# Reordered first loads, later slot scatters, and gathered x of the expert blocks transposed on TensorE

### What does this kernel compute?

```
xn = layernorm(x)                                  # 1024 wide
h = gelu(layernorm(xn @ r1_w + r1_b) * ln_g + ln_b)  # router, 512 wide
p = softmax((h @ r2_w + r2_b) / temp + route_bias)   # 6 experts
probs = p where p is among the 2 largest, else 0
eo[e] = act_e(xn @ W1[e] + b1[e]) @ W2[e] + b2[e]    # gelu if e even, silu if odd
y = x + sum_e probs[e] * eo[e] + relu(xn @ fW1 + fb1) @ fW2 + fb2
```

### What was edited?

Four parts. (1) In the first chunk, GpSimd's queue issues the x of chunk 1 behind the W1 group of f = 20 and not f = 4, and the router weights and the FFN bias between W1 and W2; the transposes of chunk 1 and the router's first product stand behind the whole first `up`; the raw x of tiles 0 and 1 stays in `yb` as residual and is not loaded again. (2) Router steps of chunks 0 and 1 stand later among the matmuls of the first `down` and the second `up`. (3) The scatters of slots are issued after the wait for the transposed x of the next chunk. (4) In the expert stage the gathered x has four buffers, is transposed on TensorE between the second and third group of the block before, into the two PSUM banks of the down product, and evicted by VectorE into two buffers of transposed x; the DMA transposes are gone, and gathers run up to four blocks ahead.

```diff
-E_XT = (36864, 38912, 81920, 83968, 86016, 88064)
-NXT = 6
+E_XT = (36864, 38912)
+E_XG = (81920, 83968)
+NXG = 4
-W1G = [(0, 2), (2, 2), (4, 4), (8, 4), ...]
+W1G = [(0, 2), (2, 2), (4, 2), (6, 2), (8, 4), ...]
...
 # TensorE: up(c), down_first
-                    if c == 0 and f in (14, 16, 18, 20):
-                        turn_x(4 + (f - 14) // 2)
-                    if c == 0 and f == 24:
-                        for i in range(4):
-                            router_h(0, i)
+                    if c == 1 and f in (1, 2):
+                        turn_hg(1, f - 1)
+                    if c == 1 and f == 4:
+                        logits(1)
-                    if f == 3:
+                    if f == 9:
                         turn_hg(0, 0)
-                    if f == 5:
+                    if f == 13:
                         turn_hg(0, 1)
-                    if f == 8:
+                    if f == 15:
                         logits(0)
-                    if f == 17:
+                    if f == 23:
                         ranks(0)
-                    if f == 20:
+                    if f == 26:
                         router_h(1, 0)
                         router_h(1, 1)
...
+            def turn_xg(b, ps0, ps1):
+                t.wait_ge(g_xg[b % NXG], 32 * (b // NXG + 1))
+                if b == 0:
+                    t.wait_ge(v_tb, 2)
+                elif b == 1:
+                    t.wait_ge(v_y, 62)
+                elif b >= 3:
+                    t.wait_ge(v_o, 4 * (b - 2))
+                for i, ps in ((0, ps0), (1, ps1)):
+                    for k in range(KD):
+                        mm = t.transpose(turned(ps)[:, k * 128:(k + 1) * 128], xgv(b, i)[:, k * 128:(k + 1) * 128],
+                                         idB[:, 0:128])
+                    mm.then_inc(s_xg, 1)
             def e_upper(b):
-                t.wait_ge(g_xt[b % NXT], 32 * (b // NXT + 1))
+                t.wait_ge(v_xg, 2 * b + 2)
                 for q in range(6):
+                    if q == 2 and b + 1 < NB:
+                        turn_xg(b + 1, ED[0], ED[1])
...
             def e_down(b):
+                    if j == 0 and b + 2 < NB:
+                        t.wait_ge(v_xg, 2 * b + 6)
...
             up(0)
+            for i in range(4):
+                turn_x(4 + i)
+            for i in range(4):
+                router_h(0, i)
             down_first()
...
 # VectorE
+            def xg_evict(b, ps0, ps1):
+                dst = big[:, E_XT[b % 2]:E_XT[b % 2] + 2048].rearrange("p (k s) -> p k s", k=KD)
+                for i, ps in ((0, ps0), (1, ps1)):
+                    v.wait_ge(s_xg, 2 * b + i + 1)
+                    ...
+                    v.tensor_copy(dst[:, :, i * 128:(i + 1) * 128],
+                                  turned(ps).rearrange("p (k s) -> p k s", k=KD)).then_inc(v_xg, 1)
...
             for b in range(1, NB):
+                if b + 1 < NB:
+                    xg_evict(b + 1, ED[0], ED[1])
                 e_b2(b - 1, 0)
...
 # SyncE
-            for b in range(2, NB):
-                turn_xg(b)
...
 # GpSimd
             def get_x(b):
-                if b >= 2:
-                    g.wait_ge(g_xt[(b - 2) % NXT], 32 * ((b - 2) // NXT + 1))
+                if b >= NXG:
+                    g.wait_ge(s_xg, 2 * (b - NXG + 1))
+                elif b >= 2:
+                    g.wait_ge(s_dn, 8 * NCH)
...
             for gi, (f0, n) in enumerate(W1G):
                 get_ffn(O_W1, dF1, f0, n, d_w1[gi])
-                if f0 == 4:
+                if f0 == 20:
                     for i in range(4):
                         g.dma_start(xraw(4 + i), dx_[(4 + i) * 128:(5 + i) * 128, :]).then_inc(d_x1[i], 16)
-                if f0 == 16:
-                    g.dma_start(r1buf[:, :] ...
-                    g.dma_start(r2buf[:, :], dR2[:, :]).then_inc(d_r, 16)
+            g.dma_start(r1buf[:, :] ...
+            g.dma_start(r2buf[:, :], dR2[:, :]).then_inc(d_r, 16)
+            g.dma_start(fb2[:, :], dFb2[:, :]).then_inc(d_fb, 16)
             for gi, (f0, n) in enumerate(W2G):
-                if gi == 7:
-                    g.dma_start(fb2[:, :], dFb2[:, :]).then_inc(d_fb, 16)
-                    g.wait_ge(v_xn, 8)
+                if f0 == 16:
+                    g.wait_ge(s_px, 4)
+                    g.wait_ge(d_xs0, 80)
+                if f0 == 20:
+                    g.wait_ge(v_xn, 8)
+                if f0 == 28:
+                    g.wait_ge(s_px, 8)
+                    g.wait_ge(d_xs1, 64)
                 get_ffn(O_W2, dF2, f0, n, d_w2[gi])
...
-            scatter_slots(0)
             for c in range(1, NCH):
                 if c < NCH - 1:
-                    scatter_slots(c)
                     g.wait_ge(d_xt[0], 32 * c)
                     g.wait_ge(d_xt[1], 32 * c)
+                    if c == 1:
+                        scatter_slots(0)
+                    scatter_slots(c)
                     cast_piece(n)
```

More of the change, by code:

```diff
@@ L46 @@
 E_OUT = 73728
-O_X1 = O_W2 + 24 * 1024
+O_XR = O_W2 + 20 * 1024
+O_X0 = O_W2 + 16 * 1024
+O_X1 = O_W2 + 28 * 1024
 RSQRT_SEED = 1597463007.0
 CASTS = 96
-W1G = [(0, 2), (2, 2), (4, 4), (8, 4), (12, 4), (16, 4), (20, 4), (24, 4), (28, 4)]
+W1G = [(0, 2), (2, 2), (4, 2), (6, 2), (8, 4), (12, 4), (16, 4), (20, 4), (24, 4), (28, 4)]
 W2G = [(0, 2), (2, 2), (4, 4), (8, 4), (12, 4), (16, 4), (20, 4), (24, 4), (28, 4)]
@@ L143, in build @@
         s_tt = sem("table_transposed")
+        s_xg = sem("gathered_x_transposed_on_pe")
         e_up = sem("expert_up_done")
@@ L170, in build @@
         v_tb = sem("table_evicted")
+        v_xg = sem("gathered_x_transposes_evicted")
         v_bb = sem("expert_bias_done")
@@ L199, in build @@
         g_prm = [sem(f"expert_params_loaded{i}") for i in range(3)]
-        g_xg = [sem("x_even_gathered"), sem("x_odd_gathered")]
-        g_xt = [sem(f"xT_landed{i}") for i in range(NXT)]
+        g_xg = [sem(f"x_gathered{i}") for i in range(NXG)]
         g_sc = [sem("out_first_added"), sem("out_second_added")]
@@ L227, in xraw @@
             if g < 4 or g >= 8:
-                b = yb if g in (2, 3) else xin
+                b = yb if g < 2 else xin
                 return b[:, (g % 2) * D:(g % 2 + 1) * D]
-            return big[:, O_X1 + (g - 4) * 2048:O_X1 + (g - 3) * 2048].bitcast(F32)
+            return big[:, O_XR + (g - 4) * 2048:O_XR + (g - 3) * 2048].bitcast(F32)
         def xn0(g):
-            if g < 4:
-                return big[:, O_H + (24 + 2 * g) * 512:O_H + (26 + 2 * g) * 512]
             if g < 8:
-                return yb[:, (g - 4) * 512:(g - 3) * 512].bitcast(BF16)
+                o = (O_X0 if g < 4 else O_X1) + (g % 4) * D
+                return big[:, o:o + D]
             return (hgG if g % 2 else xn)[:, :]
@@ L240, in hgv, with hg_bank, xgv @@
             return (hgG if i < 2 else xn)[:, (i % 2) * HR:(i % 2 + 1) * HR]
-        def rh_bank(r, i):
-            return (PB[7], PB[3], PB[4], PB[5])[i] if r == 0 else RH[i % 2]
+        def hg_bank(r, p):
+            return PB[5] if r == 1 and p == 1 else RH[p]
         def turned(ps):
             return ps[:, :].bitcast(BF16)
+        def xgv(b, i):
+            s = b % NXG
+            if s < 2:
+                return r1buf[:, s * 2048 + i * 1024:s * 2048 + (i + 1) * 1024]
+            return big[:, E_XG[s - 2] + i * 1024:E_XG[s - 2] + (i + 1) * 1024]
         prm0 = rep[:, 0:PRM]
@@ L283, in turn_hg @@
                 t.wait_ge(v_he, 4 * r + 4)
-                t.wait_ge(a_h, NF * max(r, 1))
+                if r == 1 and p == 1:
+                    t.wait_ge(v_y, 3)
+                else:
+                    t.wait_ge(a_h, NF * max(r, 1))
                 for i in (2 * p, 2 * p + 1):
@@ L287, in turn_hg @@
                         o = (i % 2) * HR + k * 128
-                        mm = t.transpose(turned(RH[p])[:, o:o + 128], hgv(i)[:, k * 128:(k + 1) * 128], idB[:, 0:128])
+                        mm = t.transpose(turned(hg_bank(r, p))[:, o:o + 128], hgv(i)[:, k * 128:(k + 1) * 128], idB[:, 0:128])
                 mm.then_inc(s_hx, 1)
@@ L298, in router_h @@
                 xo = xt0(r)
[L299 to L311, removed]
+                xt_ready(r, i)
+                if i == 0 and r == 0:
+                    t.wait_ge(d_r, 32)
+                if i == 0 and r:
+                    t.wait_ge(v_rk, r)
+                if i == 1:
+                    t.wait_ge(a_h, NF * max(r, 1))
+                if i >= 2:
+                    t.wait_ge(v_he, 4 * r + i - 1)
                 for k in range(KD):
-                    mm = t.matmul(rh_bank(r, i)[:, :], big[:, xo + k * 512 + i * 128:xo + k * 512 + (i + 1) * 128],
+                    mm = t.matmul(RH[i % 2][:, :], big[:, xo + k * 512 + i * 128:xo + k * 512 + (i + 1) * 128],
                                   r1buf[:, k * HR:(k + 1) * HR], start=(k == 0), stop=(k == KD - 1))
@@ L380, in up @@
                         t.wait_ge(a_h, n - 2)
```

(100 more changed lines are left out.)

12 lines of the change are left out of this document (1 added, 11 removed).

### Where does the old version spend its time?

The page is one execution under the profiler, slowest core; times in us unless marked ns, Lnnn a source line. Parts: engine busy times, 40 slices in busy tenths (PEclk is TensorE's granted clock), DMA queues, the critical chain, the costliest instruction groups (busy, mean ns, idle before and its releaser), DMA issues.

```text
span 1839.1 us, 27743 instructions; the slowest of 8 cores (1794.9 to 1839.1 us)
## 1 busy us (share of the span) xinstructions
PE 1746.3 (95%) x10042; PEld 968.8 (53%) x10042; DVE 592.7 (32%) x1389; ACT 722.7 (39%) x1271; POOL 443.7 (24%) x450
## 2 busy tenths in 40 slices
PE   4899999999999999999999999998979999999996
PEld 2344444443444444444444666665656666666663
DVE  4145343243423433434311232232222233222332
ACT  2321411312213122132130566664646665656652
POOL 2001112011011111110120254423324443335321
PEclk9999999999999999999999999999989999999998
DMA  9994486787595777865818897698979988999763
GB/s 212 195 172 84 86 126 134 115 118 124 99 145 127 96 134 127 142 122 92 160 39 274 203 146 137 140 158 169 202 131 148 143 151 208 249 131 161 146 168 64
DMA packets 174309, 265.71 MB, mean 144 GB/s; under 512 B 121520, under 2 KB 121904, under 8 KB 170448
## 3 DMA queue, kind: packets, MB, share of 16 engines
q0 software_dynamic: 52112, 180.33, 52.0%
q1 hardware_dynamic: 121488, 82.60, 25.7%
q10 hardware_dynamic: 576, 1.02, 0.2%
HBM read 418.47 MB, written 102.24 MB: 283 GB/s over the span
## 4 chain that ended last, share of the span: by engine, by line
PE 72%; DMA 18%; issue 4%; DVE 2%; POOL 1%; another core or an unknown queue 1%; ACT 1%; DVEq 0%; POOLq 0%; ACTq 0%; SPq 0%
PE ps L386 23%; PE ps L392 18%; PE ps L478 15%; PE ps L495 14%; DMA y<-big,reps 5%; DMA y<-xin,reps 3%; DMA big<-ws,reps 3%; DMA big<-fW 3%; PE ps L313 2%; DMA y<-yb 2%; DMA yb<-x 2%; POOL r1buf L1170 0%; POOL big L1137 0%; DMA y<-yb,reps 0%
## 5 line engine op out<-in xcount | busy, mean ns | idle before, releaser
L386 PE MATMUL ps<-big 128*128 128x512 bf16 x2024 | 448.2, 384 | 20.2 <-DMA big<-fW 6.7
L392 PE MATMUL ps<-big 128*128 128x512 bf16 x2048 | 447.9, 379 | 1.1 <-ACT big L565 1.1
L495 PE MATMUL ps<-big 128*128 128x512 bf16 x1776 | 392.6, 381 | 20.8 <-DMA big<-ws,reps 19.6
L478 PE MATMUL ps<-big 128*128 128x256 bf16 x3552 | 396.4, 274 | 5.9 <-ACT big L589 4.2
L478 PEld LDWEIGHTS ps<-big 128*128 128x128 bf16 x3552 | 348.6, 98 | 55.7 <-issue 6.9
L589 ACT ACTIVATE big<-ps,bb,big 128x256 bf16<-128x256 f32 x576 | 280.5, 574 | 200.7 <-PE ps L478 186.8
L386 PEld LDWEIGHTS ps<-big 128*128 128x128 bf16 x2024 | 199.2, 99 | 264.8 <-issue 34.4
L565 ACT ACTIVATE big<-ps,csts 128x512 bf16<-128x512 f32 x256 | 174.8, 687 | 398.8 <-PE ps L386 376.3
L392 PEld LDWEIGHTS ps<-big 128*128 128x128 bf16 x2048 | 198.5, 98 | 236.4 <-issue 2.0
L495 PEld LDWEIGHTS ps<-big 128*128 128x128 bf16 x1776 | 174.2, 98 | 226.0 <-issue 26.5
L589 ACT ACTIVATE big<-ps,bb,reps 128x256 bf16<-128x256 f32 x312 | 151.1, 575 | 108.3 <-PE ps L478 107.2
(11 more groups left out here) (129 smaller groups left out, 699.9 us busy)
## 6 DMA issues: line engine op xcount, KB each, us to landing
ws<-eW POOLq DMA_DIRECT2D x96, 384.0 KB, 9.8
yb<-x SPq DMA_DIRECT2D x34, 512.0 KB, 10.1
y<-yb SPq DMA_DIRECT2D x32, 512.0 KB, 5.7
big<-fW POOLq DMA_DIRECT2D x14, 1024.0 KB, 79.0
xin<-x SPq DMA_DIRECT2D x26, 512.0 KB, 13.1
xs<-xn SPq DMA_DIRECT2D x12, 256.0 KB
xs<-hgG SPq DMA_DIRECT2D x12, 256.0 KB
big<-fW POOLq DMA_DIRECT2D x4, 512.0 KB, 44.7
```

The source lines that it names most:

```text
L386: mm = t.matmul(UPB[n % 3][:, :], big[:, O_W1 + f * 1024 + k * 128:O_W1 + f * 1024 + (k + 1) * 128], big[:, xo + k * 512:xo + (k + 1) * 51 ...
L392: return t.matmul(dn_bank(hn)[:, :], big[:, O_H + f * 512 + i * 128:O_H + f * 512 + (i + 1) * 128], big[:, O_W2 + f * 1024 + h * 512:O_W2 ...
L478: mm = t.matmul(EB[q][:, j * 256:(j + 1) * 256], big[:, w + f * 1024 + k * 128:w + f * 1024 + (k + 1) * 128], big[:, x0 + k * 256:x0 + (k ...
L495: mm = t.matmul(ED[h][:, :], big[:, h0 + f * 256 + i * 128:h0 + f * 256 + (i + 1) * 128], big[:, w + f * 1024 + h * 512:w + f * 1024 + (h ...
```

### How long did it take before?

| What | Value |
|---|---|
| Time, median of 3 runs | 1854.31 us (1848.31 to 1870.66) |
| Profiled execution's own time | 1841.33 us |
| Span of its slowest core (core 0) | 1839.1 us |
| Spans of the other cores | 1794.9 to 1823.5 us |
| TensorE busy | 1746.3 us (95%) |
| TensorE waiting for weight loads from DMA, all | 6.7 + 8.4 us FFN, 19.6 + 1.7 us experts |
| TensorE before its first matmul | 12.5 us |
| VectorE, ScalarE, GpSimd busy | 592.7, 722.7, 443.7 us |
| DMA moved | 265.71 MB, mean 144 GB/s |
| Share of the 16 DMA engines: software queue, hardware queue | 52.0%, 25.7% |
| Chain that ended last | TensorE 72%, DMA 18%, issue 4% |

### Faster or slower?

Slower: a run takes 2.1% more time than it did.

The changed kernel takes 1889.03 us (median of 4 runs, 1874.81 to 2145.68), the kernel before in the same runs 1851.31 us. The ratio is 1.0211, 95% interval 1.013 to 1.0291: slower, though the runs leave open whether by more than 2%. An execution can fall into a slower state in which the cores of one die are granted a lower clock, as in the run of 2145.68 us (0.84 to 0.85 on cores 0 to 3, 0.98 on the others): ratios use undisturbed runs alone, medians use all, and where cores 0 to 3 of a profiled execution were disturbed, cores 4 to 7 are read. The profiled execution took 1874.81 us, with a span of 1873.3 us on its slowest core (core 3) and 1860.2 to 1871.8 us on the others.

The account below looks back on a forecast made before the run. TensorE, busy 95% of the span, was taken to set the end. The terms summed as 1854 - 15 + 33 - 14 = 1858 us, taken as 1853 us for the slowest core's lost surplus, range 1833 to 1874 us.

Parts of the forecast that it names:

- the loads of the first chunk: First chunk: loads moved behind W1 remove two W1 waits, 13.9 us, and about 3 us of lowered clock; term -15 us.
- the transposes on TensorE: Expert stage: 16 TensorE transposes in each of 37 blocks cost 0.9 us a block, nearly all on the path; term +33 us.
- the waits for expert weights: Expert stage: without DMA transposes weights land sooner; of 19.6 us of waits, plus lower clock behind each, 14 us return.
- the later scatters: Slot scatters issued later: they touch no TensorE wait of any size; term 0.
- such waits for W2: First chunk: W2 must come 17 us earlier and stands behind the moved loads, which could give some of the gain back.
- VectorE takes the transposes' evictions without delay: Expert stage: VectorE, busy 178 of 600 us, evicts the transposes without delaying TensorE.
- its surplus over the others: Whole kernel: other cores start up to 40 us below the slowest, which likely loses its surplus; 1858 becomes 1853 us.

### Why was the prediction wrong?

The forecast was 1853 us, no change, from a sum of three terms and a zero: -15 us for the loads of the first chunk, +33 us for the transposes on TensorE, -14 us for the waits for expert weights that fewer DMA transposes give back, and 0 for the later scatters. Measured were 1889.03 us, 2.1% slower. The step that failed is the zero: "The later scatters touch no TensorE wait of any size: 0."

**The main cause is the place of the slot scatters.** Issued directly ahead of four casts of expert weights, at the start of each down stage, they make these casts crawl: in the first 8 us behind the first cast the engines moved 23 to 62 GB/s in the six chunks of core 4, where the same four casts, issued at the same point but 22 to 34 us behind the scatters, ran at 77 to 143 GB/s. The store of y then lands late (median 13.4 instead of 3.7 us), the load of the residual x, which waits for it, starts 16.4 instead of 7.9 us behind the store in chunk 4, VectorE computes the router's mask only behind it, and TensorE waits for the mask up to 7.8 us a chunk, 34 us in all on core 4 and 24 us on the mean core, and its matmuls run slower behind each wait. With the scatters put back alone the expert stage began at 1012 instead of 1037 us; with the scatters moved alone in the kernel before, it began at 1041 instead of 1011 us. So the move costs 25 to 30 us on the mean core. That the loss passes through the mask is shown by the kernel that computed the mask ahead of the residual, with the scatters still late: it had no wait for the mask left and began the expert stage at 1009 us, although its casts and its store of y were still slow; on two of its cores the stage began at 1031 us because of a wait at another place whose cause is open. That the casts merely came later is not the cause: with the scatters early and the same casts held until the down stage, chunks 1 to 7 took only 3 us more than with the scatters put back alone (cores 4 to 7). I had looked only for waits that the scatters already caused, found none, and did not ask what they would collide with at their new place.

**The first chunk, forecast at -15 us.** It was mis-sized. TensorE had waited 13 to 16 us for FFN W1. It now waits 6 to 8 us for W1 and 4 to 6 us for W2, on the mean core 11.9 instead of 14.8 us in all. The forecast feared such waits for W2 and gave them 2 us. The first down product starts 11 us earlier, and the second up 10 us earlier with late scatters, but only 3 us earlier once the scatters are back at their early place; there the expert stage then begins at 1012.2 us against 1011.2 before. Nor are the 10 us all due to the new order: in the kernel before, the move of the scatters alone brought the second up 3 us forward. With late scatters in both, the expert stage begins at 1037.4 us with the new order of loads and router steps and at 1040.9 without it. So by the start of the expert stage the new order is worth 3 us or nothing, and not 15.

**The expert stage, forecast at +33 and -14 us.** This was right in mechanism, and in size for the transposes. A block took 21.73 instead of 20.84 us, 33 us over 37 blocks, and the waits for expert weights went from up to 28.6 us to zero. The mean core paid 22 us, since few cores had waited as long as the slowest; with this part alone the stage took 813.0 instead of 790.5 us. Cores that had not waited lost most (core 4, 30 us). The slowest core before, core 0, lost 9 us and not the 19 of the forecast: it took back 24 us and not 14, namely 21.3 us of waits and the lowered clock behind them.

**VectorE takes the transposes' evictions without delay.** This held: TensorE shows no gap from 1200 to 1800 us on core 3, where VectorE is busy 212 of 600 us.

**The sum.** Per mean core -10 (to the second up), +36 (FFN chunks 1 to 7) and +22 (experts) give 48 us; measured are 48.5. The slowest core rose by 34 us, since the kernel before had its slowest core 22 us above the mean, and the changed one 7 us. The forecast had taken off 5 us because the core that was slowest would lose its surplus over the others. That was sound, and says nothing of the mean core, which lost 48 us.

The Trainium skill says in DMA: Bandwidth & Descriptors, section "Issuing engines are not separate DMA queues", that transfers started by ScalarE, SyncE or GpSimd run on the same 16 DMA engines and interleave. The traces agree: SyncE's store of y slows from 3.7 to 13.4 us with GpSimd's casts, from 9.3 to 25.0 us. The same page of the Trainium skill, section "Specifications", has transfers under 512 bytes done by read-modify-write; the scatters write rows of 8 bytes, but that this is what slows the casts behind them, no run here shows.

### What carries over to other kernels?

Before small scatters or other tiny transfers are moved, look at what stands behind them in the same queue at the new place: here large transfers issued directly behind them ran two to six times slower for their first 8 us, and a store of another queue landed later too. Where an engine's program has a wait for a late load ahead of a short result that TensorE needs, put the short result first; here that alone took back 28 us on the mean core. And work moved from the DMA engines to a TensorE without gaps cost its full time on every core here, 33 us, while the waits that it removed, 0 to 29 us, were long on a few cores only.

### What did the runs show of the hardware that was not expected?

- The same 48.97 MB of GpSimd's queue took 39 to 44% of the DMA engines' time between 180 and 1000 us in the kernels with early scatters and 47 to 51% in the two with late ones that had moved all of it by then (cores 4 and 7). While the eight scatters of chunk 4 are issued in the changed kernel, the engines are hardly busy (share 0.02 on core 4); the low rate shows in the 8 us after them. Which of the two transfers is slow in itself stays open: no run had the scatters' rows widened or left out.
- With early scatters ScalarE's relus came late on cores 1 and 3, and TensorE waited 14 to 18 us there; late scatters reduced this to 4 us in the changed kernel. Waits of TensorE on core 1 in the FFN chunks, before and after, show this and the price paid for it. Why ScalarE stalled is open; the trace puts 24 us of its waits before to an unknown source.

```profile
PE ps L386 <- ACT big L565: 14.2, 6, 4.0
```

```profile
PE ps L336 <- DVE msk L792: 14.5, 6, 4.0
```
